# Attention with q and k rotated by VectorE products on swapped rows instead of permutation matmuls

### What is the reference?

```python
qkv = h @ wqkv
q, k, v = jnp.split(qkv, 3, axis=-1)            # then split in heads of 64
q = l2norm(q) * qs
k = l2norm(k) * ksc
rotate_half(x) = concatenate([-x2, x1])         # x1, x2: halves of the 64 features
q = q * cos * scale + rotate_half(q) * sin * scale
k = k * cos / scale + rotate_half(k) * sin / scale
o = local_attention(q, k, v)                    # softmax of 8*q@k^T in the window, @ v
x = x + o @ wo
```

### Which lines change?

The permutation constant, `pe_turn` and its waits are gone. `dve_sin` now makes four products of 32 partitions, each of which reads 32 rows of q (or k) and of the sine table and writes to the 32 rows of the other half; the table's signs and the vector of scales on the host are set for that. `pe_square_sums` waits for the last reader of the PSUM bank directly. The order on VectorE changes: the sine product and the sum of q come before the first division, those of k and the ends of both before the second.

```diff
 def pe_square_sums(e, m, s, l, what, w, ic):
     e.wait_ge(s("a_sq"), 2 * g + (1 if what == "q" else 2))
-    e.wait_ge(s("a_t2"), 2 * g + (1 if what == "q" else 2))
+    if what == "q":
+        e.wait_ge(s("a_rk"), 2 * g - 1)
+        e.wait_ge(s("p2_ysb"), NC)
+    else:
+        e.wait_ge(s("a_rq"), 2 * g + 1)
 ...
 def pe_attn(e, m, s, l):        # pe_turn of q and k taken out of prologue and steps
 ...
 def act_copy_qk(e, m, s, l, what, w, ic):
-    e.wait_ge(s("a_turn"), 2 * (g - 1) + (1 if what == "q" else 2))
+    e.wait_ge(s("a_t2"), 2 * (g - 1) + (1 if what == "q" else 2))
 ...
 def dve_sin(e, m, s, l, what, w, ic):
-    e.wait_ge(s("a_turn"), 2 * g + j + 1)
+    x = (m.lay[l].qb, m.lay[l].kb)[j]
+    e.wait_ge(s("a_" + what + "b"), g + 1)
     e.wait_ge(s("a_kf" if j == 0 else "a_t3"), g + j)
-    e.e.tensor_tensor(m.lay[l].t2, m.pb[R_BANK], m.lay[l].rope[w % 2][:, 1024 * j + 512:1024 * j + 1024],
-                      ALU.mult).then_inc(s("a_t2"), 1)
+    for r in range(0, 128, 32):
+        x0 = r + 32 if r % 64 == 0 else r - 32
+        i = e.e.tensor_tensor(m.lay[l].t2[r:r + 32, :], x[x0:x0 + 32, :],
+                              m.lay[l].rope[w % 2][x0:x0 + 32, 1024 * j + 512:1024 * j + 1024], ALU.mult)
+    i.then_inc(s("a_t2"), 1)
 ...
 def dve_attn(e, m, s, l):       # the 16 steps
         if front:
             dve_cos(e, m, s, l, "q", w + 1, ic)
+            dve_sin(e, m, s, l, "q", w + 1, ic)
+            dve_q_sum(e, m, s, l, w + 1, ic)
         dve_div(e, m, s, l, w, ic, 0)
         if front:
             dve_cos(e, m, s, l, "k", w + 1, ic)
-            dve_sin(e, m, s, l, "q", w + 1, ic)
         if wo:
             dve_residual(e, m, s, l, w - 1, 2 * ic)
         if front:
-            dve_q_sum(e, m, s, l, w + 1, ic)
+            dve_sin(e, m, s, l, "k", w + 1, ic)
+            dve_k_end(e, m, s, l, w + 1, ic)
+            dve_q_end(e, m, s, l, w + 1, ic)
         dve_div(e, m, s, l, w, ic, 1)
         if front:
-            dve_sin(e, m, s, l, "k", w + 1, ic)
-            dve_q_end(e, m, s, l, w + 1, ic)
-            dve_k_end(e, m, s, l, w + 1, ic)
             dve_k_scale(e, m, s, l, w + 1, ic)
```

More of the change, by code:

```diff
@@ L109, in __init__ @@
         din("w2p", (2, 16, 128, 1408))
-        for nm in ("ident", "perm", "blk"):
+        for nm in ("ident", "blk"):
             din(nm, (128, 128))
@@ L129, in __init__ @@
         self.identb = m.b(128)
-        self.perm = m.b(128)
         self.blk = m.b(128)
@@ L312, in pool_consts_b @@
 def pool_consts_b(e, m, s):
-    for t, nm in ((m.perm, "perm"), (m.blk, "blk"), (m.masks, "masks"), (m.maskA, "maskA")):
+    for t, nm in ((m.blk, "blk"), (m.masks, "masks"), (m.maskA, "maskA")):
         e.e.dma_start(out=t, in_=m.d[nm]).then_inc(s("consts_b"), 16)
-CONSTS_B = 4 * 16
+CONSTS_B = 3 * 16
 def dve_consts(e, m, s):
@@ L1300, in pe_front @@
     i.then_inc(s("a_" + what + "m"), 1)
[L1303 to L1315, removed]
 def pe_square_sums(e, m, s, l, what, w, ic):
@@ L1384, in pe_attn @@
             pe_square_sums(e, m, s, l, "q", 0, ic - 1)
-            pe_turn(e, m, s, l, "k", 0, ic - 1)
         if ic < 4:
@@ L1391, in pe_attn @@
             pe_front(e, m, s, l, "v", 0, ic)
-            pe_turn(e, m, s, l, "q", 0, ic)
         if l == 0 and ic < 3:
@@ L1415, in pe_attn @@
             pe_front(e, m, s, l, "k", w + 1, ic)
-            pe_turn(e, m, s, l, "q", w + 1, ic)
         scores(1)
@@ L1425, in pe_attn @@
         pe_values(e, m, s, l, w, ic, 1)
-        if front:
-            pe_turn(e, m, s, l, "k", w + 1, ic)
         scores(1)
@@ L2227, in host_consts @@
     out["masks"] = np.where(np.concatenate([r[None, :] <= r[:, None], r[None, :] >= r[:, None]], axis=1), 0.0, -1e30).astype(np.float32)
-    out["perm"] = (r[:, None] == (r // 64 * 64 + (r % 64 + 32) % 64)[None, :]).astype(np.float32)
     out["blk"] = (r[:, None] // 64 == r[None, :] // 64).astype(np.float32)
@@ L2239, in host_consts @@
     cos, sin = np.cos(freqs), np.sin(freqs)
-    sgn = np.concatenate([-np.ones(FDH // 2), np.ones(FDH // 2)])
+    sgn = np.concatenate([np.ones(FDH // 2), -np.ones(FDH // 2)])
     tables = (cos * scale, sin * scale * sgn[None, :], cos / scale, sin / scale * sgn[None, :])
@@ L2276, in prep_core_inputs @@
     m["wqkv"] = np.ascontiguousarray(g("L0_ffn_wqkv"))
-    half = FDH // 2
     qs, ks = g("L0_ffn_q_scale"), g("L0_ffn_k_scale")
-    turned = [np.concatenate([t[:, half:], t[:, :half]], axis=1) for t in (qs, ks)]
-    m["qks"] = np.ascontiguousarray(np.stack([np.tile(t, (1, 2)) for t in (qs, turned[0], ks, turned[1])],
+    m["qks"] = np.ascontiguousarray(np.stack([np.tile(t, (1, 2)) for t in (qs, qs, ks, ks)],
                                              axis=2)).astype(np.float32)
```

### Where does the old version spend its time?

The page is one execution under the profiler, slowest core; times in us unless marked ns, Lnnn a source line. Parts: engine busy times, 40 slices in busy tenths (PEclk is TensorE's granted clock), DMA queues, the critical chain, the costliest instruction groups (busy, mean ns, idle before and its releaser), DMA issues.

```text
span 2353.5 us, 31315 instructions; the slowest of 8 cores (2336.8 to 2353.5 us)
## 1 busy us (share of the span) xinstructions
PE 1933.9 (82%) x10067; PEld 880.7 (37%) x10240; DVE 1114.9 (47%) x1621; ACT 850.0 (36%) x1546; POOL 382.5 (16%) x398
## 2 busy tenths in 40 slices
PE   2688888835577888679999999778876799999998
PEld 1233333324433333234444444333332344444444
DVE  6688787649954332642222233434336422222355
ACT  5223133324446677331111002567763111110122
POOL 1010101127730004530000000000045300001000
PEclk9799999965588999789999999889998899999999
DMA  9611111475410001003222242100010122224344
GB/s 215 106 38 53 36 46 45 121 130 126 113 50 9 2 1 28 10 0 63 36 36 41 43 67 49 28 10 1 1 28 9 27 45 36 36 37 80 81 153 161
DMA packets 93309, 129.41 MB, mean 55 GB/s; under 512 B 41856, under 2 KB 59392, under 8 KB 93152
## 3 DMA queue, kind: packets, MB, share of 16 engines
q0 software_dynamic: 28928, 71.05, 17.3%
q1 hardware_dynamic: 64224, 56.35, 8.0%
HBM read 156.48 MB, written 29.36 MB: 79 GB/s over the span
## 4 chain that ended last, share of the span: by engine, by line
PE 67%; DVE 10%; issue 9%; ACT 6%; DMA 3%; POOL 2%; SPq 1%; DVEq 1%; ACTq 0%; another core or an unknown queue 0%; POOLq 0%
PE ps L1862 24%; PE pw L1992 10%; PE pw L1299 5%; PE pw L788 4%; PE ps L2050 3%; PE pw L812 3%; PE pw L1362 3%; PE ps L1343 3%; PE pw L2074 2%; DMA arena<-v_d 2%; DVE arena L547 2%; PE ps L1348 2%; POOL arena L1837 2%; PE pw L1373 1%; DVE arena L1592 1%
## 5 line engine op out<-in xcount | busy, mean ns | idle before, releaser
L1862 PE MATMUL ps<-arena 128*128 128x512 bf16 x2760 | 616.8, 382 | 36.5 <-DVE arena L1880 33.2
L1862 PEld LDWEIGHTS ps<-arena 128*128 128x128 bf16 x2816 | 275.1, 98 | 377.9 <-issue 49.0
L1880 DVE SCALAR_TENSOR_TENSOR arena<-ps,arena 128x512 bf16<-128x512 f32 x176 | 131.5, 750 | 464.8 <-ACT arena L1873 464.8
L1873 ACT ACTIVATE arena<-ps,arena 128x512 bf16<-128x512 f32 x176 | 121.0, 687 | 522.3 <-PE ps L1862 522.2
L1992 PE MATMUL pw<-arena 128*128 128x512 bf16 x1035 | 227.1, 379 | 1.1
L1491 ACT ACTIVATE arena<-ps,arena 128x512 bf16<-128x512 f32 (+1 forms) x448 | 204.6, 525 | 27.9 <-PE ps L1348 25.9
L1633 DVE TENSOR_TENSOR arena<-pw,arena 64x512 bf16<-64x512 f32 x64 | 44.1, 688 | 235.5 <-ACT arena L1506 235.5
L1992 PEld LDWEIGHTS pw<-arena 128*128 128x128 bf16 x1056 | 103.4, 98 | 124.6
L1849 POOL DMA_DIRECT2D arena<-w1p x44 | 23.6, 538 | 707.1 <-PE ps L1862 416.4
L812 PE MATMUL pw<-arena 128*128 128x512 bf16 x500 | 125.9, 401 | 7.6 <-ACT arena L724 4.6
L788 PE MATMUL pw<-arena 128*128 128x512 bf16 x496 | 123.7, 402 | 1.5 <-issue 1.0
(11 more groups left out here) (181 smaller groups left out, 2650.8 us busy)
## 6 DMA issues: line engine op xcount, KB each, us to landing
arena<-w1p POOLq DMA_DIRECT2D x44, 512.0 KB, 5.1
arena<-w2p POOLq DMA_DIRECT2D x32, 352.0 KB, 5.4
arena<-x POOLq DMA_DIRECT2D x16, 512.0 KB, 4.2
out<-arena SPq DMA_DIRECT2D x16, 512.0 KB, 2.6
arena<-x SPq DMA_DIRECT2D x3, 2048.0 KB, 23.3
arena<-wqkv POOLq DMA_DIRECT2D x2, 3072.0 KB, 25.4
kk_d<-arena SPq DMA_DIRECT2D x32, 128.0 KB, 1.8
rq_d<-arena SPq DMA_DIRECT2D x32, 128.0 KB, 1.8
```

The costliest lines, as they stand in the source:

```text
L1862: i = e.e.matmul(m.pb[2 * (n % 2) + a], y.w1[p % 4][:, k * 256 + a * 128:k * 256 + a * 128 + 128], m.xn_at(k, t * 512, 512), start=(k == 0 ...
L1880: e.e.scalar_tensor_tensor(y.h4[p][:, t * 512:(t + 1) * 512], m.pb[2 * (n % 2)], y.b1v[:, 2 * p:2 * p + 1], y.ggb[n % 2], ALU.add, ALU.mul ...
```

### What were the times without the change?

| | before |
|---|---|
| time, median of 3 (lowest to highest) | 2353.32 us (2352.25 to 2354.71) |
| span of the profiled execution, slowest core | 2353.5 us |
| spans of the 8 cores | 2336.8 to 2353.5 us |
| mean granted TensorE clock, median of the two dies | 0.915 and 0.919 |
| TensorE (PE) busy | 1933.9 us, 82% |
| VectorE (DVE) busy | 1114.9 us, 47% |
| ScalarE (ACT) busy | 850.0 us, 36% |
| GpSimd (POOL) busy | 382.5 us, 16% |

### What was predicted before the run?

TensorE's in-order queue, waiting at the square sums, was taken as the bound. Waits of 84.3 us plus 24.3 us of permutation products gave about 109 us; two thirds, 72 us, saved: 2353 to 2281 us, range 2253 to 2315.

### Faster or slower?

Change in run time: -4.1%.

| | before | after |
|---|---|---|
| time, median | 2352.97 us (6 executions) | 2259.25 us (6 executions) |
| ratio after/before | | 0.959, 95% interval 0.9577 to 0.9602 |
| span of the profiled execution, slowest core | 2353.5 us | 2254.9 us |
| mean granted TensorE clock, the two dies | 0.915, 0.919 | 0.927, 0.926 |
| TensorE / VectorE / ScalarE busy | 82 / 47 / 36% | 84 / 53 / 37% |

The kernel is faster by 93.7 us by the medians.

What follows compares the result with a forecast made beforehand.

Steps and rivals of the forecast that it cites:

- The bound and the main cause: Attention steps: TensorE's in-order queue stands still at the square sums, waiting for VectorE's sine product; 84.3 us over the kernel.
- The ceiling of 109 us: Most the change could save: 84.3 us of TensorE waits before the square sums plus 24.3 us of permutation products.
- The third of the ceiling given back: Attention steps: a third of the 109 us was expected to turn into waits around the exponentials, leaving 72 us saved.
- that floor: Attention step: hardly below 14 us, as ScalarE is busy 12.8 us per step, in order and coupled to TensorE.
- The added products: VectorE's sine product: four 32-row products, 1.7 us against 0.69 us for one, without delaying the first division.
- the rival in which products of 1.5 us each delay it: First division of each step ends 1.4 us late, 24 times, nothing recovered: about 2387 us; chance of slower 0.04.

### Why was the prediction right in direction and range, and which terms were mis-sized?

**The bound and the main cause: right.** The prediction said that TensorE's in-order queue bounds attention and stands still at the square sums, which wait for VectorE's sine product. That is the main cause of the gain, and it was shown by putting things back. The kernel before lost 84.3 us to these waits (58.5 for q, 25.8 for k); in the changed kernel TensorE waits nowhere for the sine product. Putting back the wait alone cost 7.7 us (2264.3 us against 2256.6), putting back the old order on VectorE alone cost nothing (2253.9 us), and putting back both gave 2418.4 us. Those last two kernels differ in the wait alone and by 164.5 us, with 148.9 us of TensorE's waits for the product between them. So the waits are the main cause, and in a kernel without the permutation matmuls either half of the change is enough to take nearly all of them out of the steps. The new order with the permutation matmuls kept was not run.

**The ceiling of 109 us: one term was too large.** Beside the waits it counted 64 permutation matmuls at 0.379 us, 24.3 us. With as many products of the same size put back on TensorE in front of the square sums, without waits, the kernel took 2256.4 us, 0.2 us less than without them. The chain of work of the changed kernel (the work that ended last, each piece started by the one before), over one step, shows why (start us, us, what):

```profile
812.40 0.23 PE ps L1336 x2
...
812.83 0.63 ACT arena L1489
...
813.55 0.69 DVE arena L1620
...
814.38 1.25 PE pw L1350 x8
...
817.95 0.23 PE ps L1336 x2
...
818.55 0.60 ACT arena L1440
...
819.17 0.38 ACT arena L1474
...
819.68 0.63 PE ps L1331 x2
```

Twice in a step the path leaves TensorE: from 812.63 to 814.38 us for the reciprocal and the division that release the bank of the values, and from 818.18 to 819.68 us for ScalarE's copy of v and an exponential that release a bank of the scores. The square sums and the output projection run in the shadow of these two hand-overs, and the products put beside them still find room there: the step is 14.42 us with them and 14.41 without. The permutation matmuls stood elsewhere, in front of scores, and the chain of the kernel before has them on it, twice in a step, this one and another at 808.50 us:

```profile
803.08 0.22 PE pw L1315
```

By this row 64 of them are worth an estimated 14 us (64 x 0.22). They were not put back at that place, so their share of the gain stays open, between nothing and some 14 us; the forecast's 24.3 us read the busy time of matmuls that overlap as a price.

**The third of the ceiling given back: 36 us forecast, the place partly wrong.** The prediction expected a third of the ceiling to turn into waits around the exponentials, since ScalarE is busy 12.8 us of a step of 18. TensorE's waits for the exponentials at the scores grew from 3.2 to 9.5 us, 6.3 us instead of 36; its waits for the division at the values grew from 25.0 to 42.7 us, 17.7 us that the prediction didn't count at all. Together 24.0 us. That ScalarE's work would lie on the path of the step was right: with its copy of v made twice, a step at full clock grew from 14.41 to 15.12 us. But the chain runs on TensorE for about 11.2 of the 14.41 us (all but the two hand-overs), so it is not ScalarE's busy time that sets the step. A step of the second window measures 14.41 us, and the prediction said hardly under 14; in a layer's first window, where there is no output projection, the four steps took 61.2 us before and 48.4 and 45.6 us after, 11 to 12 us each, so there that floor did not hold.

**The clock, left out of the sum.** The removed waits returned more than their length: 164.5 us for 148.9 us in the pair of kernels that differ in the wait alone, about 1.1 for 1. Here are TensorE's busy times in this pair, from the first to the last division of both layers together, first without the wait, then with it:

```profile
sum 422.62, PE 364.47 PEld 163.43 DVE 250.17 ACT 342.05 POOL 73.33; mean PE 182.24 PEld 81.72 DVE 125.09 ACT 171.03 POOL 36.66
```
```profile
sum 581.58, PE 415.82 PEld 177.49 DVE 252.59 ACT 350.06 POOL 73.34; mean PE 207.91 PEld 88.75 DVE 126.29 ACT 175.03 POOL 36.67
```

Of the 159.0 us between them, TensorE idles 107.6: 128.6 us of waits for the product, less other waits in whose place they came. For 51.4 us it is busy longer with the same matmuls, as its granted clock falls from 0.97 and 0.95 (first and second layer) to 0.87 and 0.85. Since the ends of matmuls are modelled, the split is rough. In the kernel before, two steps in a row have a wait of 1.95 us in front of the square sums of q. The eight matmuls of the values behind it took 1.25 us in the first, at a granted clock of 1.00, and 2.26 us in the second, at 0.53 (825.1 to 827.6 us), near the lower of the two levels. The Trainium skill ("TensorE: Matmul & The Clock Gate", Part 1) says that an array that has been idle falls from 2.4 to 1.2 GHz; the second of these steps agrees, and the first shows that not every such wait brings the fall.

**The added products: right in the steps, left out in the prologues.** The prediction expected four products to take 1.7 us and to be done before the step's first division is due. They take 1.71 us, and the sum of q behind them ends at 813.17 us, before ScalarE's reciprocal at 813.45: the first division isn't delayed, and the rival in which products of 1.5 us each delay it did not come about. With one unswapped product in place of the four, the step is as long (57.69 us for four), but the kernel takes 2244.9 us, 11.7 us less. Most of that is paid in the two prologues, which the prediction did not price: the first layer's first division starts 8.55 us earlier with the one product, and the second layer's prologue is 3.3 us shorter. There ScalarE's copies of q and k wait for the four products (11.7 and 7.9 us in the two prologues, 35.5 us over the kernel; before, they did not wait for VectorE).

So 72 us were forecast and 93.7 measured, inside the stated range but near its lower end (2259 us, of 2253 to 2315), and in part by luck, as terms were missed both ways. From the first to the last division of both layers the time fell by 92.2 us (516.9 to 424.8 us). TensorE idles 58.7 us less there (120.4 to 61.7 us) and is busy 33.4 us less (396.5 to 363.1 us). Of that, 18.5 us are the permutation matmuls in the trace, and the rest goes with a granted clock of 0.95 and 0.97 instead of 0.91; some 40 matmuls are missing in the trace of the kernel before, so the split is rough. The gain was larger than forecast because 24.0 us instead of 36 came back as new waits and because the clock rose; against that stood the price of the four products in the prologues.

### What carries over to other kernels?

In this kernel's in-order queue the waits were worth their length and something more (164.5 us for 148.9 us), since the clock fell with them; matmuls that ran in the shadow of a hand-over cost nothing as long as they found room there (14.42 us a step against 14.41). So first ask of every instruction whether its wait is on the path, then whether its work is. A wait can be removed either by dropping the dependency or by making the producer early: here one was enough, and undoing only one of them cost 7.7 us or nothing, while undoing both cost 162 us. Price the prologue by itself, since the room that hides new work in the steady steps may be missing there, as it was for the four products.

### What did the runs show of the hardware?

Products on 32 partitions cost what products on 128 cost: 0.417 us at the median for 512 bf16 elements, 0.416 on 128 partitions. Four that change the starting partition took 1.71 us, 0.43 us apart, while full-height ones start 0.34 us apart (756.51 and 756.84 us). The Trainium skill ("VectorE: DVE Perf Modes", section "Two Vector instructions with no wait between them") says that an instruction whose operands start in another group of 32 partitions than the last one's starts only when all earlier ones have ended; these four agree, each starting 0.01 us after the one before has ended.

In the first layer's prologue four products took 5.80 us, while GpSimd worked on SBUF. The first two of the four and GpSimd's operations in the changed kernel:

```profile
666.75 2.45 DVE L1578 TENSOR_TENSOR arena<-arena 32x512 bf16<-32x512 bf16 x1
```
```profile
669.21 2.47 DVE L1578 TENSOR_TENSOR arena<-arena 32x512 bf16<-32x512 bf16 x1
```
```profile
664.38 4.54 POOL L1168 TENSOR_TENSOR arena<-arena 128x1024 f32<-128x1024 f32 x1 [3.29 <-DVE arena L1117]
669.07 2.34 POOL L1170 TENSOR_TENSOR arena<-arena 128x1024 f32<-128x1024 f32 x1
```

Each of the two products ended some 0.28 us after the GpSimd operation that ran beside it (669.20 after 668.92 us, 671.68 after 671.41); the other two took 0.42 us each. The first GpSimd operation is slowed too: the same operation took 2.35 us at 655.46, and this one ran beside VectorE's products on 128 partitions (665.29 to 666.72 us). The Trainium skill ("SBUF — State Buffer", section "SBUF: two separate sides") says that VectorE and GpSimd share a pair of ports that one holds for a whole instruction while the other stands still, for VectorE instructions with two operands in SBUF; these rows agree. The kernel before read one operand of the sine product from PSUM, and its products never took over 0.693 us. The runs did not test this by itself.
